# One transformer program on one core: the first attention's causal mask moved to the row maxima, and its four engines' orders replaced

### What does this kernel compute?

```python
def _L0_attn_ref(x, w_attn, b_attn, w_proj, b_proj):      # B, T, C, H = 8, 256, 128, 16; D = 8
    qkv = (x @ w_attn + b_attn).reshape(b, t, 3, H, D).transpose(2, 0, 3, 1, 4)
    q, k, v = (qkv[0], qkv[1], qkv[2])
    scores = jnp.einsum('bhtd,bhsd->bhts', q, k) / jnp.sqrt(jnp.float32(D))
    scores = scores + slopes[None, :, None, None] * pos[None, None, None, :]
    scores = jnp.where(causal[None, None], scores, -jnp.inf)
    attn = jax.nn.softmax(scores, axis=-1)
    y = jnp.einsum('bhts,bhsd->bhtd', attn, v)
    return y.transpose(0, 2, 1, 3).reshape(b, t, c) @ w_proj + b_proj
...
x = x + _L0_attn_ref(_layernorm(x, axis=-1), ...)
x = x + _L0_ffn_ref(_layernorm(x, axis=-1), ...)           # six layers of local attention and feed-forward
```

### What was edited?

The identity matmuls that added the mask are gone, with the two bf16 tiles. Queries are scaled by the negated factor, so PSUM holds negated scores (the row that carries the position slopes is negated too), and VectorE's two row maxima become two operations that add a mask of +1e30, write the masked block back to PSUM and accumulate the minimum; ScalarE's exponential takes scale -1. The loop of slots becomes, on TensorE, VectorE, ScalarE and GpSimd, a written list per batch that reaches over three batches, and the waits that stood between slots move into the functions. SyncE's loop follows GpSimd's new order. The split fold has two buffers and two semaphores in place of one each. Of the written lists only the first and last calls of TensorE's are shown.

```diff
-            causal_s = sb0("causal_s", [P, P])
-            causal_b = sb0("causal_b", [P, P], BF16)
+            causal_s = sb0("causal_s", [P, KEYS])
...
-            u_split = sb0("u_split", [P, 2, 2, HALF], F32R)
+            u_split = sb0("u_split", [P, 2, 2, 2, HALF], F32R)
...
                     def split_u(layer, half):
                         pool.wait_ge(u_raw_a.sem, u_raw_a.at(layer, half))
-                        if (layer, half) != (0, 0):
-                            pool.wait_ge(u_stored.sem, 16 * (2 * layer + half))
+                        if layer > 0:
+                            pool.wait_ge(u_stored[half].sem, u_stored[half].at(layer - 1, 15))
...
                     def row_max(b, n):
                         dve.wait_ge(s_p.sem, s_p.at(b, n))
                         s = ps[:, score_bank(b, n), :]
-                        V.tensor_reduce(nmax[:, n, 0:1], s[:, 0:P], AX_X, ALU.max, negate=True)
-                        V.tensor_reduce(nmax[:, n, 1:2], s[:, P:KEYS], AX_X, ALU.max, negate=True).then_inc(max_d.sem, 1)
+                        for t, cols in enumerate((slice(0, P), slice(P, KEYS))):
+                            last = V.tensor_tensor_reduce(s[:, cols], s[:, cols], causal_s[:, cols], 1.0, -NEG, ALU.add, ALU.min, nmax[:, n, t:t + 1])
+                        last.then_inc(max_d.sem, 1)
...
-                        S.activation(p0[:, n % 4, 0:P], s[:, 0:P], ACT.Exp, bias=nmax[:, n, 0:1], accum_out=rsum[:, b % 2, 0, h:h + 1])
+                        S.activation(p0[:, n % 4, 0:P], s[:, 0:P], ACT.Exp, bias=nmax[:, n, 0:1], scale=-1.0, accum_out=rsum[:, b % 2, 0, h:h + 1])
...
-                                M.matmul(ps[:, score_bank(b, n), cols], q4[rows, b % 2, j, t * P:(t + 1) * P], k4[rows, b % 2, j, 0:seen],
-                                         start=t == 0, stop=False)
-                        for n in heads:
-                            diagonal = ps[:, score_bank(b, n), :].rearrange("p (t k) -> p t k", t=TT)[:, :, 0:P]
-                            M.matmul(diagonal, ident_b[:, :], causal_b[:, None, :].broadcast_to([P, TT, P]),
-                                     start=False, stop=True).then_inc(s_p.sem, 1)
+                                last = M.matmul(ps[:, score_bank(b, n), cols], q4[rows, b % 2, j, t * P:(t + 1) * P], k4[rows, b % 2, j, 0:seen],
+                                                start=t == 0, stop=t == TT - 1)
+                                if t == TT - 1:
+                                    last.then_inc(s_p.sem, 1)
...
+                    def sequence(b):
+                        after, before, last = b + 1, b - 1, b - 2
+                        if 0 <= before < B:
+                            values(HG * before + 0)
+                        if 0 <= before < B:
+                            scores(before, 6)
+                        if 0 <= before < B:
+                            transpose_p(H0 * before + 9)
+                        if 1 <= b < B:
+                            project_heads(b, 1, 0)
...
+                        if 0 <= b < B:
+                            scores(b, 5)
+                        if 0 <= b < B:
+                            transpose_p(H0 * b + 7)
+                        if 1 <= after < B:
+                            project_heads(after, 0, 1)
+                        if 0 <= b < B:
+                            transpose_p(H0 * b + 8)
...
-                    for g in range(SLOTS):
-                        b, i = divmod(g, 8)
-                        scores(b, i)
-                        if g > 0:
-                            transpose_p(2 * g - 2)
-                            transpose_p(2 * g - 1)
-                        if g >= 3 and g % 2 == 1:
-                            values((g - 3) // 2)
-                        between(b, i)
...
+                    for b in range(-1, B + 2):
+                        sequence(b)
...
-            causal = np.where(k <= q, f(0), f(NEG)).astype(f)
+            causal = np.where(k <= q, f(0), f(-NEG)).astype(f)
+            causal = np.concatenate([causal, np.zeros((P, P), f), causal], 1)
```

More of the change, by code:

```diff
@@ L126, in build @@
         qk_stored = [signal(f"qk_stored{i}", 16) for i in range(2)]
-        u_stored = signal("u_stored", 32)
+        u_stored = [signal(f"u_stored{half}", 16) for half in range(2)]
         spilled = signal("spilled", 16)
@@ L346, in _ @@
                     sp.dma_start(w2_s[:, :, :], w2[0, :, :, :]).then_inc(w2_in.sem, 16)
-                    for b in range(1, B + 1):
-                        if b >= 2 and b - 2 < L:
-                            for item in range((b - 2) * QK_BANKS, (b - 1) * QK_BANKS):
+                    for b in range(B):
+                        if 1 <= b <= L:
+                            store_u(b - 1, 1)
+                            if b < L:
+                                load_fold(b, 1)
+                            for item in range((b - 1) * QK_BANKS, b * QK_BANKS):
                                 store_qk(item)
@@ L352, in _ @@
                                     load_raw(item + 2)
[L353 to L362, removed]
+                        if b < L:
+                            store_u(b, 0)
+                            if b + 1 < L:
+                                load_fold(b + 1, 0)
+                        spill(b)
+                        if b == 2:
                             for i in range(2):
                                 sp.wait_ge(qk_stored[i].sem, 16 * QK_BANKS // 2)
-                            sp.wait_ge(u_stored.sem, u_stored.at(0, 31))
-                        if 3 <= b < 7:
-                            for j in range(2 * b - 6, 2 * b - 4):
+                            for half in range(2):
+                                sp.wait_ge(u_stored[half].sem, u_stored[half].at(0, 15))
+                        if 2 <= b < 6:
+                            for j in range(2 * b - 4, 2 * b - 2):
                                 load_weights(sp, j, j)
@@ L427, in rope_table @@
                         return last
+                    def sequence(b):
+                        third, after = b + 3, b + 1
+                        if 1 <= b < L + 1:
+                            split_u(b - 1, 1)
+                        if 3 <= third < B:
+                            layernorm(third, 0)
+                        if 1 <= b < L + 1:
+                            split_qk(QK_BANKS * (b - 1) + 0)
+                        if 1 <= b < L + 1:
+                            split_qk(QK_BANKS * (b - 1) + 1)
+                        if 1 <= b < L + 1:
+                            split_qk(QK_BANKS * (b - 1) + 2)
+                        if 1 <= b < L + 1:
+                            split_qk(QK_BANKS * (b - 1) + 3)
+                        if 3 <= third < B:
+                            add_bias(third)
+                        if 1 <= after < L + 1:
+                            split_u(after - 1, 0)
+                        if 0 <= b < B:
+                            layernorm(b, 1)
                     layernorm(0, 0)
@@ L445, in _ @@
                     last.then_inc(tables_ready.sem, 1)
[L446 to L456, removed]
+                    for b in range(-3, B + 0):
+                        sequence(b)
                 @block.vector
@@ L533, in evac_pT, with sequence @@
                         V.tensor_copy(pT0[:, head % 8, :], ps[:, BANK_PT + n % 2, 0:KEYS]).then_inc(pT_d.sem, 1)
-                    def between(b, i):
-                        before, after = b - 1, b + 1
-                        if i == 0 and before >= 0:
-                            invert_sums(before)
-                        if i == 0 and b == 0:
-                            shift_k(0, 1)
-                        if i == 2 and before >= 0:
+                    def sequence(b):
+                        second, after, before, last = b + 2, b + 1, b - 1, b - 2
+                        if 0 <= before < B:
+                            row_max(before, 9)
+                        if 0 <= before < B:
+                            evac_pT(H0 * before + 6)
+                        if 0 <= before < B:
+                            row_max(before, 10)
+                        if 0 <= before < B:
+                            row_max(before, 11)
+                        if 1 <= b < B:
+                            shift_k(b, 0)
+                        if 0 <= before < B:
+                            evac_pT(H0 * before + 8)
+                        if 0 <= before < B:
+                            row_max(before, 12)
+                        if 0 <= before < B:
+                            row_max(before, 13)
+                        if 0 <= last < B:
+                            moments(last, 1)
+                        if 2 <= second < B:
+                            moments(second, 0)
+                        if 0 <= before < B:
+                            evac_pT(H0 * before + 10)
+                        if 0 <= before < B:
+                            row_max(before, 14)
```

(218 more changed lines are left out.)

77 lines of the change are left out of this document (21 added, 56 removed).

### What does the profiler show before the change?

One profiled execution on the slowest core, in us unless ns is written; L12 is line 12 of the kernel. 1 busy time (PEld: TensorE's weight loads), 2 busy tenths in 40 slices (PEclk: granted clock), 3 DMA queues, 4 the chain that ended last, 5 costly groups with the idle time before them and its releaser, 6 DMA issues.

```text
span 1744.6 us, 64821 instructions
## 1 busy us (share of the span) xinstructions
PE 1674.8 (96%) x26560; PEld 1334.1 (76%) x26560; DVE 1469.5 (84%) x2057; ACT 1268.7 (73%) x2641; POOL 1283.4 (74%) x1744
## 2 busy tenths in 40 slices
PE   7999968999999999999999999999999999999996
PEld 5666636888787788788888777888888887788874
DVE  5666647999898899899999888998999998899984
ACT  6787745777777777777777777777777776777773
POOL 5867657778777687787777777777778777777860
PEclk9999979999999999999999999999999999999997
DMA  3467705656764565846566665658666566666653
GB/s 118 170 226 278 253 31 134 141 129 146 200 160 118 129 147 126 242 111 160 117 148 167 180 150 114 146 123 234 138 147 141 122 150 193 145 143 137 139 130 103
DMA packets 101384, 265.29 MB, mean 152 GB/s; under 512 B 26720, under 2 KB 34912, under 8 KB 101088
## 3 DMA queue, kind: packets, MB, share of 16 engines
q1 hardware_dynamic: 101088, 261.13, 59.4%
HBM read 45.02 MB, written 27.26 MB: 41 GB/s over the span
## 4 chain that ended last, share of the span: by engine, by line
PE 77%; SPq 4%; issue 2%; DMA 1%; DVE 1%; ACT 1%; POOL 0%; ACTq 0%; DVEq 0%; POOLq 0%
PE ps L1500 11%; PE ps L1517 10%; PE ps L1558 10%; PE ps L1502 10%; PE ps L1501 9%; PE ps L1537 8%; PE ps L1608 6%; PE ps L1547 5%; SPq L953 3%; PE ps L1619 3%; PE ps L1530 2%; DMA w_t<-weights_dram 1%; PE ps L1577 1%; PE ps L1585 1%; DVE rot L1135 1%
## 5 line engine op out<-in xcount | busy, mean ns | idle before, releaser
L1036 POOL TENSOR_TENSOR rot<-rot 128x512 f32<-128x512 f32 x384 | 485.3, 1285 | 103.1 <-DVE rot L1135 103.1
L1135 DVE TENSOR_TENSOR rot<-ps,rope_l 128x1024 f32<-128x1024 f32 x384 | 468.1, 1221 | 52.2 <-ACT sq L1292 34.8
L1302 ACT ACTIVATE un<-ps 128x512 f32<-128x512 f32 x384 | 229.5, 598 | 243.5 <-PE ps L1502 193.1
L1500 PE MATMUL ps<-w_t,xs_hi 128*128 128x512 f32 x768 | 380.4, 495 | 16.4 <-DVE rot L1135 8.6
L1079 POOL TENSOR_TENSOR rot<-rot,rnorm 128x1024 f32<-128x1024 f32 x192 | 365.9, 1906 | 21.3
L1502 PE MATMUL ps<-w_t,xs_lo 128*128 128x512 f32 x768 | 305.8, 398 | 0.7 <-issue 0.7
L1501 PE MATMUL ps<-w_t,xs_hi 128*128 128x512 f32 x768 | 303.9, 396 | 0.0
L1292 ACT ACTIVATE sq<-ps 128x512 f32<-128x512 f32 x384 | 229.6, 601 | 70.1 <-PE ps L1502 69.5
L1121 DVE TENSOR_REDUCE ssum<-sq 128x16 f32<-128x1024 f32 x192 | 233.2, 1215 | 28.9 <-ACT sq L1292 28.9
L1517 PE MATMUL ps<-ident_s,rot 128*128 128x128 f32 x1536 | 237.1, 277 | 3.0 <-ACT kT L1318 1.7
L1517 PEld LDWEIGHTS ps<-ident_s,rot 128*128 128x128 f32 x1536 | 178.8, 141 | 52.7 <-issue 23.6
(11 more groups left out here) (120 smaller groups left out, 2974.6 us busy)
## 6 DMA issues: line engine op xcount, KB each, us to landing
vk<-un SPq DMA_DIRECT2D x1440, 128.0 KB
w_t<-weights_dram SPq DMA_DIRECT2D x48, 512.0 KB, 6.9
weights_dram<-u_split SPq DMA_DIRECT2D x12, 1024.0 KB, 5.1
weights_dram<-qk_split SPq DMA_DIRECT2D x24, 512.0 KB, 4.5
raw<-wqk_dram SPq DMA_DIRECT2D x24, 256.0 KB, 5.1
wvt_s<-wvt_dram SPq DMA_DIRECT2D x12, 256.0 KB, 4.5
wo_s<-wo_dram SPq DMA_DIRECT2D x12, 256.0 KB, 5.0
w_s<-w_dram SPq DMA_DIRECT2D x6, 341.0 KB
```

What stands on the lines that cost most here:

```text
L1036: last = G.tensor_tensor(cos[:, :, s, :], cos[:, :, s, :], sin[:, :, 1 - s, :], ALU.add)
L1135: V.tensor_tensor(dst, src[:, None, :, :].broadcast_to([P, 2, H // 2, D]), tab[:, :, None, :].broadcast_to([P, 2, H // 2, D]), ALU.mult).t ...
L1500: M.matmul(bank, x_hi, w_t[:, j, 0, :], start=True, stop=False)
```

### How fast was the old version?

| | before |
|---|---|
| median of three runs, lowest to highest | 1746.44 us, 1739.48 to 1750.12 us |
| the profiled execution: time, span | 1746.46 us, 1744.6 us |
| TensorE busy, share of the span | 1674.8 us, 96% |
| VectorE (DVE) busy | 1469.5 us, 84% |
| ScalarE (ACT) busy | 1268.7 us, 73% |
| GpSimd (POOL) busy | 1283.4 us, 74% |
| first projection of the second stage | 236.26 us from the span's start |

### What happened to the run time?

The edit saved 1.1% of the run time.

The changed kernel took 1725.07 us (median of four runs, 1722.74 to 1732.96), the kernel before 1747.97 us beside it: a ratio of 0.9889, 95% interval 0.9848 to 0.993, so about 19 us or 1.1% less by the ratio (22.9 us between the medians). The profiled execution of the changed kernel was the slowest of its four, with 1732.96 us and a span of 1731.2 us (before 1744.6 us). TensorE's first projection of the second stage starts at 222.82 us where it started at 236.26 us before: 13.44 us earlier, and the span is 13.4 us shorter. All of the profiled difference lies in the first stage; no trace shows why the medians differ by more.

A forecast was written before the change was run, and what follows sets the result against it. The prediction took TensorE to bound the first stage, the first 236 us or so. Its terms, -14.7 (mask), -2 (gaps) and +5 us (waits), summed to about -12 us: 1734.5 us, between 1723 and 1749.

The forecast's parts named there:

- three cases: Whole kernel's time against the kernel before: faster by over 1% (chance 0.27), within 1% (0.65), slower by over 1% (0.08).
- That TensorE bounds the first stage: First stage, about 236 us: TensorE is the bound, busy 19.45 us of a 20 us window from its middle.
- the mask lies on the path with 0.23 us a slot, 14.7 us in all: First stage, TensorE: removing the identity matmuls, which delay the transposes 0.23 us in each of 64 slots, saves 14.7 us.
- the new order recovers 2 us of gaps: First stage, TensorE: of some 5 us of gaps over ten 20 us windows, the new order recovers 2 us.
- VectorE needs 41 us more and that 5 us of waits come back: First stage: 256 VectorE operations cost 0.16 us more each, 41 us; later maxima give back 5 us as waits for exponentials.
- The other side, VectorE as the bound at 20.4 us of work in 20 us: First stage: accumulator reads cost 0.21 us, VectorE gets 69 us more and becomes the bound; 1752 us, no chance of its own.
- The net of -12 us: Whole kernel: -14.7 us for the mask, -2 us for gaps, +5 us for waits, giving 1734.5 us.

### Why was the prediction right in its direction, and which terms were mis-sized?

The kernel got 1.1% faster (ratio 0.9889, 0.9848 to 0.993), to 1725.07 us; the forecast was 1734.5 us, and the measured time lies inside its range of 1723 to 1749, near the lower end. Of the three cases "within 1%" had been given 0.65 and "faster by over 1%" only 0.27; the measured ratio falls just into the second. The main cause is that one steady batch of the first stage, from a batch's transposes of the reciprocal sums to the next batch's, fell from 27.14 to 24.19 us, 2.95 us less, because the mask's matmuls left TensorE's queue and the new lists left no recorded gap in it; neither did it alone. With the mask moved and the old slots kept, the batch fell by 0.77 us and the kernel did not get faster (ratio 1.0004); with the new lists and the mask on TensorE the batch fell by 1.36 us and the kernel gained 0.32%; together 1.11%. So 0.82 us of the 2.95 a batch is there only with both. In time some 0.8% needs both (an estimate; about 0.4 to 1.3% by the three intervals), and that includes what the mask alone lost outside the steady batches: 2.3 us in the first batch, where the clock had fallen, and 4.7 us at the stage's end.

**That TensorE bounds the first stage.** Right. Once the mask was off, TensorE was busy 20.00 of 20.00 us from 120 to 140 us, where it had been busy 19.45, and the second stage began 13.44 us earlier in the profiled execution.

**That the mask lies on the path with 0.23 us a slot, 14.7 us in all.** About right in size in the kernel as changed, and not as a property of the mask. By the new lists it is worth 1.59 us a batch (25.78 against 24.19), 12.7 us over eight batches, near the 14.7. In the old slots only 0.77 us a batch came out, and none of it reached the time. In the steady part TensorE's recorded waits for exponentials and copies rose from 6.3 to 8.6 us, and the transposes behind the scores took 1.09 us more a batch from start to start; at the stage's end TensorE waited 2.82 us for a layer norm on GpSimd, which had stood 7.17 us behind a weight load; and the first batch came 2.3 us later at a fallen clock. A back-to-back queue in the old trace showed what TensorE did, not that the other engines could feed it faster.

**That the new order recovers 2 us of gaps.** This is the first term that was mis-sized. With the mask left on TensorE, the orders alone took 1.36 us off a batch (27.14 to 25.78) and 5.6 us off the kernel, and with them the mask's matmuls are worth 1.59 us a batch in place of 0.77. The forecast counted the idle time in the busy column, 0.55 us in 20, and took part of it; recorded idle time was 0.77 us a batch, so 0.6 us of what the orders recovered was no recorded gap, and only the distance from start to start shows it. Which change of the order recovered it was not isolated.

**That VectorE needs 41 us more and that 5 us of waits come back.** This is the second mis-sized term, and the step that failed. The forecast charged each of 256 masked operations 0.06 us for the second source and 0.1 us for a read of the accumulator, and expected TensorE to wait for the late maxima. VectorE's busy time rose by 12.3 us (1469.5 to 1481.8). The second source was sized about right for 256 columns (466 ns against 415) and too high for 128 (304 against 283); the accumulator read was there, recorded with 142 ns, but the operation behind it starts together with it, so the 0.1 us a read was too much by all of it. The Trainium skill says in "VectorE: DVE Perf Modes", section on two Vector instructions with no wait between them, that an operation which also writes out its accumulator is two instructions; the trace agrees, with 256 reads for 256 operations. The waits did not come: in the changed kernel with a plain reduction, which leaves the mask out, the batch is 24.18 us, against 24.19. ScalarE's waits for the row extremes even fell, from 44.0 to 17.1 us over the stage; with the new lists and the mask still on TensorE they were 19.8 us, with the mask alone moved 39.5 us, so the lists do that.

**The other side, VectorE as the bound at 20.4 us of work in 20 us.** It did not occur; VectorE was busy 16.23 of 20 us in the steady part.

The net of -12 us was thus short of the measured -19 us because two terms erred in the same direction: too little for the order, and a give-back that was not there. The sum also treated its terms as independent, which the 0.77 and 1.59 us a batch for the same mask contradict. That the mask's term came out near 14.7 us is partly luck: it was read from the old slots, in which the mask by itself was worth no time. The change also lost something that the forecast did not name: in the profiled execution TensorE ran 17 us of its first batch at a granted clock of 0.50 behind 1.73 us of idle time, and 2.7 us of the stage were gone by that batch's end (46.99 against 44.32 us).

### What carries over to other kernels?

Work taken off a saturated engine pays only as far as the queues beside it can run at the new pace; here the same mask was worth 0.77 us a batch with the old orders and 1.59 us with the new. Plan such a move and the orders together, and when one of them is tried alone, judge it by the distance between batches and not only by the time. In-order lists of several engines are one schedule: GpSimd's and SyncE's new lists, with their two buffers, beside the others' old ones made this kernel 4.1% slower, the reverse 1.0%, in both cases with a lower granted clock besides. Measure a period by a step that each batch does once: here the recorded idle time of TensorE was 0.77 us a batch, and another order of the same matmuls recovered 1.36 us.

### What did the hardware show that was not expected?

An accumulator read on VectorE is recorded with 142 ns but adds nothing to the distance between operations: the copy behind it starts at the same 120.26 us, 0.38 us behind a masked minimum of 466 ns, where it started 0.33 us behind a plain reduction of 415 ns.

TensorE's granted clock fell from 1.00 to 0.50 (2.4 to 1.2 GHz) around 20 us, behind 1.73 us of idle time, and stayed there until about 37 us although TensorE was busy throughout; in the kernel before, idle times of 0.38 us at most at this place left it at 1.00, and four matmuls in the idle time kept it at 1.00. Of the eight profiled kernels the five with 1.51 to 1.73 us of idle time there fell and the three with at most 0.52 us did not; behind the same 1.73 us the clock stayed down 17 us once and about 3 us another time, which stays open. The Trainium skill, "TensorE: Matmul & The Clock Gate", Part 1, says that the slower clock is the default state and that activity releases it; the trace agrees in so far as the filled idle time kept the clock, and no run here shows why the clock stayed down for 17 us under a busy record. With it the first batch came 5.0 us later than with the idle time filled (46.99 against 41.95 us); that this is less than half of the 17 us was not explained.
